# The 16-expert mixture on tokens grouped by expert, in 31 tiles of 128 gathered through DRAM

### Which function is being tuned?

```python
router_logits = x @ router_w.T                       # x (1024, 128), 16 experts
top_vals, top_idx = jax.lax.top_k(router_logits, 2)
weights = jax.nn.softmax(top_vals, axis=-1)
combine = zeros((1024, 16)).at[arange(1024)[:, None], top_idx].set(weights)
for wg, wu, wd, ce in experts:                       # wg, wu (128, 256), wd (256, 128)
    hid = jax.nn.silu(x @ wg) * (x @ wu)
    out = out + ce[:, None] * (hid @ wd)
```

### Which lines change?

The mixture is computed for chosen pairs of token and expert alone. TensorE and VectorE count for each pair its rank in its expert and from that its slot in a list of 31 tiles of 128 slots, each tile of one expert (2048 pairs, up to 15 tiles of padding). GpSimd gathers the token rows of a tile from a copy in DRAM; TensorE transposes them; tokens are now the stationary operand and the weights stream, 512 columns for gate and up together, at an offset that is read into a register. The results go to DRAM, and 16 gathers (two for each of 8 tiles of tokens) bring them back, where VectorE weighs and adds them. All 16 experts' weights, high and low, stay in SBUF; GpSimd splits experts 0 to 7 alone, ScalarE and GpSimd share 8 to 15. Buffers of other stages move to make room, and the 8-expert mixture keeps its form with weights loaded in two turns.

Cut to its core (SyncE, TensorE, ScalarE, VectorE, GpSimd in this order):

```diff
+            for m in range(ROUNDS):
+                n = min(2, TILES - 2 * m)
+                sp.wait_ge(s["y_ready"], DONE["y_ready"] + m + 1)
+                sp.dma_start(y_rows[2 * m * P:(2 * m + n) * P].rearrange("(t p) c -> p t c", t=n),
+                             ys[:, m % 4, 0:n * P].rearrange("p (t c) -> p t c", t=n)).then_inc(y_stored[m % 4], 16)
...
+            pe.wait_ge(s["sel_ready"], DONE["sel_ready"] + 2)
+            rank_half(1, 2).then_inc(s["ranks_mm"], 1)
+            keep_clock(10, 4)
+            pe.wait_ge(s["starts_ready"], DONE["starts_ready"] + 1)
+            for hf in range(2):
+                pe.wait_ge(s["places_ready"], DONE["places_ready"] + hf + 1)
+                for k in range(2):
+                    for t in range(4 * hf, 4 * hf + 4):
+                        m = mm(ps[:, 3, 0:32], places[:, k * NT + t, :], begun[:, k * NT + t, :],
+                               start=(hf == 0 and k == 0 and t == 0), stop=(k == 1 and t == NT - 1))
+            m.then_inc(s["rows_mm"], 1)
+            keep_clock(10, 4)
+            def turn_gathered(g):
+                if g >= 1:
+                    pe.wait_ge(s["xg_split"], DONE["xg_split"] + g)
+                n = min(4, TILES - 4 * g)
+                pe.wait_ge(xg_in[g % 2], 16 * (4 * (g // 2) + n))
+                for j in range(4 * g, 4 * g + n):
+                    m = tr(ps[:, 5, tile(j % 4)], xg[:, j % GATHERS, :], ident)
+                m.then_inc(s["xg_T"], 1)
+            def gate_up2(j):
+                off[j] = pe.value_load(offsets[0:1, j:j + 1], min_val=0, max_val=(E2 - 1) * EW)
+                pe.wait_ge(s["xg_split"], DONE["xg_split"] + j // 4 + 1)
+                pe.wait_ge(s["w2_split"], min(j, E2 - 1) + 1)
+                if j >= 3:
+                    pe.wait_ge(s["hidden"], DONE["hidden"] + j - 2)
+                y, cols = ps[:, 2 + j % 3, :], slice(j % 8 * P, (j % 8 + 1) * P)
+                mm(y, x_hi[:, cols], w2[:, 0, bass.ds(off[j], 2 * FF)], start=True, stop=False)
+                mm(y, x_lo[:, cols], w2[:, 0, bass.ds(off[j], 2 * FF)], start=False, stop=False)
+                mm(y, x_hi[:, cols], w2[:, 1, bass.ds(off[j], 2 * FF)], start=False, stop=True).then_inc(s["gu_mm"], 1)
+            def turn_hidden(j):
+                m_ = j // 2
+                pe.wait_ge(s["hidden"], DONE["hidden"] + j + 1)
+                if j % 2 == 0 and m_ >= 2:
+                    pe.wait_ge(s["hl_ready"], DONE["hl_ready"] + m_ - 1)
+                for f in range(2):
+                    m = tr(ps[:, 6 + m_ % 2, tile(2 * (j % 2) + f)], hid[:, j % 4, f * P:(f + 1) * P], ident)
+                if j % 2 or j == TILES - 1:
+                    m.then_inc(s["hidden_T"], 1)
+            def down2(m_):
+                pe.wait_ge(s["hl_ready"], DONE["hl_ready"] + m_ + 1)
+                if m_ >= 2:
+                    pe.wait_ge(s["y_ready"], DONE["y_ready"] + m_ - 1)
+                n = min(2, TILES - 2 * m_)
+                for t in range(n):
+                    o = off[2 * m_ + t]
+                    for f in range(2):
+                        cols = tile(2 * t + f)
+                        at_ = bass.ds(o + (2 * FF + f * C), C)
+                        mm(ps[:, m_ % 2, t * 2 * P:(t + 1) * 2 * P], hid_hi[:, m_ % 4, cols], w2[:, :, at_],
+                           start=(t == 0 and f == 0), stop=False, skip_group_check=True)
+                        m = mm(ps[:, m_ % 2, t * 2 * P:t * 2 * P + P], hid_lo[:, m_ % 4, cols], w2[:, 0, at_],
+                               start=False, stop=(t == n - 1 and f == 1), skip_group_check=True)
+                m.then_inc(s["y_mm"], 1)
+            turn_gathered(0)
+            pe.wait_ge(s["offsets_ready"], DONE["offsets_ready"] + 1)
+            for j in range(TILES):
+                gate_up2(j)
+                if j >= 2:
+                    turn_hidden(j - 2)
+                if j % 2 and j >= 5:
+                    down2((j - 5) // 2)
+                if j % 4 == 1 and j // 4 + 1 < GROUPS4:
+                    turn_gathered(j // 4 + 1)
...
+            def swish2(j):
+                act.wait_ge(s["gu_mm"], DONE["gu_mm"] + j + 1)
+                if j >= 3:
+                    act.wait_ge(s["hidden"], DONE["hidden"] + j - 2)
+                a(sil[:, j % 3, :], ps[:, 2 + j % 3, 0:FF], ACT.Silu).then_inc(s["gated"], 1)
+            def high_hidden(m_):
+                n = min(2, TILES - 2 * m_) * FF
+                act.wait_ge(s["hidden_T"], DONE["hidden_T"] + m_ + 1)
+                if m_ >= 4:
+                    act.wait_ge(s["y_mm"], DONE["y_mm"] + m_ - 3)
+                a(hid_hi[:, m_ % 4, 0:n], ps[:, 6 + m_ % 2, 0:n], ACT.Copy).then_inc(s["hh_ready"], 1)
+            high_gathered(0)
+            for j in range(TILES):
+                swish2(j)
+                if j % 2 and j >= 3:
+                    high_hidden((j - 3) // 2)
+                if j % 4 == 2 and j // 4 + 1 < GROUPS4:
+                    high_gathered(j // 4 + 1)
...
+            ranks(0, 0)
+            find_places(0)
+            for step in second_half[0:3]:
+                step()
+            choose(1)
+            ranks(1, 2)
+            slots_begin(2)
+            slots_end()
+            find_places(1)
+            rows_of_slots()
+            experts_of_tiles()
+            link(second_half[5]())
...
+            for j in range(TILES):
+                multiply2(j)
+                if j % 2 and j >= 3:
+                    low_hidden((j - 3) // 2)
+                if j % 4 == 2 and j // 4 + 1 < GROUPS4:
+                    low_gathered(j // 4 + 1)
+                if j % 2 == 0 and j >= 6:
+                    results_out((j - 6) // 2)
...
+            def combine2(hf):
+                dve.wait_ge(yg_in[hf], gathered[hf] + 8 * 16)
+                for t in range(4 * hf, 4 * hf + 4):
+                    link(v.scalar_tensor_tensor(t2[:, t, :], yg[:, 0, t, :], rs[:, 7, t:t + 1], t1[:, t, :], ALU.mult, ALU.add))
+                    last = v.scalar_tensor_tensor(t2[:, t, :], yg[:, 1, t, :], rs[:, 8, t:t + 1], t2[:, t, :], ALU.mult, ALU.add)
+                last.then_inc(s["t2_ready"], 1)
+                dve.wait_ge(s["t2_ready"], hf + 1)
...
+            pool.wait_ge(s["xh_stored"], 32)
+            pool.wait_ge(s["rows_ready"], DONE["rows_ready"] + 1)
+            for j in range(TILES):
+                if j >= GATHERS:
+                    pool.wait_ge(s["xg_T"], DONE["xg_T"] + (j - GATHERS) // 4 + 1)
+                g.indirect_dma_start(out=xg[:, j % GATHERS, :], out_offset=None, in_=x_rows,
+                                     in_offset=bass.IndirectOffsetOnAxis(ap=rows_i[:, j:j + 1], axis=0))\
+                    .then_inc(xg_in[j // 4 % 2], 16)
+                if j in (7, 8, 9, 10):
+                    late_low_weights(12 + j - 7)
+            for k in range(4):
+                pool.wait_ge(y_stored[k], 16 + 16 * (ROUNDS // 4))
+            for t in range(NT):
+                for k in range(2):
+                    g.indirect_dma_start(out=yg[:, k, t, :], out_offset=None, in_=y_rows,
+                                         in_offset=bass.IndirectOffsetOnAxis(ap=slot_i[:, k * NT + t:k * NT + t + 1], axis=0))\
+                        .then_inc(yg_in[t // 4], 16)
```

More of the change, by code:

```diff
@@ L15 @@
 BF16 = mybir.dt.bfloat16
+I32 = mybir.dt.int32
 ACT = mybir.ActivationFunctionType
@@ L57 @@
 }
+PAIRS_ALL = 2 * TOK
+TILES = PAIRS_ALL // P + E2 - 1
+ROUNDS = (TILES + 1) // 2
+GROUPS4 = (TILES + 3) // 4
+GATHERS = 8
 OUT_PARTS = (range(0, 4), range(4, NT - 1), range(NT - 1, NT))
@@ L81 @@
 logits gap gap_out factors_ready ce_ready
-w_high w_split x_high x_split ce_T ceT_ready weight gate up silu scaled hid hid_high hid_split down t2T_ready t2_T moe_t_ready
+xh_stored
+w2_split
+w_high w_split x_high x_split ce_T ceT_ready weight gate up silu scaled hid hid_high hid_split down t2_ready
 bq4_ready pick_ready
@@ L93, in hybrid_kernel @@
         s = {n: ctx.enter_context(nc.semaphore(n)) for n in SEMAPHORES}
+        s.update({n: s[earlier] for n, (earlier, _) in LATER.items()})
         x_loaded = [ctx.enter_context(nc.semaphore(f"x_loaded{h}")) for h in range(2)]
-        w_loaded = [ctx.enter_context(nc.semaphore(f"w_loaded{k}")) for k in range(RING)]
+        w2_in = [ctx.enter_context(nc.semaphore(f"w2_in{k}")) for k in range(4)]
+        xg_in = [ctx.enter_context(nc.semaphore(f"xg_in{k}")) for k in range(2)]
+        gathered = [16 * len([j for j in range(TILES) if j // 4 % 2 == k]) for k in range(2)]
+        y_stored = [*x_loaded, s["pack_a_in"], s["pack_b_in"]]
+        w3_in, yg_in = w2_in[0:2], xg_in
+        x_rows = nc.dram_tensor("x_rows", (TOK, C), F32, kind="Internal").ap()
+        y_rows = nc.dram_tensor("y_rows", (TILES * P, C), F32, kind="Internal").ap()
         ps = ctx.enter_context(nc.psum_tensor("ps", [P, 8, BANK], F32))
@@ L198, in hybrid_kernel @@
         zrstd = sb("zrstd", [P, NT])
-        tb = tiled(part(area_d, 0))
         t1 = tiled(flat(x))
```

(168 more changed lines are left out.)

430 lines of the change are left out of this document (247 added, 183 removed).

### What did one profiled run look like?

How to read it: one execution, slowest core, us unless ns; L and a number is a source line. 1 busy time by engine, 2 the same in 40 slices (tenths; PEclk the granted TensorE clock), 3 DMA queues, 4 the chain that set the end, 5 groups by cost and what they waited for, 6 DMA issues and landing times.

```text
span 424.3 us, 6153 instructions
## 1 busy us (share of the span) xinstructions
PE 396.3 (93%) x1936; PEld 288.3 (68%) x1936; DVE 275.7 (65%) x608; ACT 239.7 (56%) x529; POOL 202.6 (48%) x180
## 2 busy tenths in 40 slices
PE   6999888999998779999999999999899998999995
PEld 2453344777877557777777777777677775777773
DVE  3367685556778797566666666656586779656662
ACT  1442445866777735565565475568675263566553
POOL 8500004000013755697598689536135135569754
PEclk8899999999999989999999999999899998999999
DMA  7200000000001300031022013000013000000000
GB/s 256 99 2 1 1 2 0 0 2 2 1 2 41 106 5 1 2 92 56 2 74 74 0 38 105 8 0 2 1 39 98 15 0 2 1 0 2 1 25 25
DMA packets 4860, 12.50 MB, mean 29 GB/s; under 512 B 480, under 2 KB 1504, under 8 KB 4704
## 3 DMA queue, kind: packets, MB, share of 16 engines
q1 hardware_dynamic: 4832, 12.15, 9.1%
HBM read 11.63 MB, written 0.52 MB: 29 GB/s over the span
## 4 chain that ended last, share of the span: by engine, by line
PE 76%; DVE 12%; ACT 5%; issue 3%; DMA 1%; POOL 1%; POOLq 0%; SPq 0%; ACTq 0%; DVEq 0%
PE ps L566 9%; PE ps L568 9%; PE ps L567 9%; PE ps L576 5%; PE ps L463 5%; PE ps L578 5%; PE ps L577 4%; PE ps L698 3%; PE ps L687 3%; PE ps L436 3%; PE ps L453 3%; PE ps L552 2%; DVE area_a L1662 2%; DVE area_a L1667 2%; PE ps L645 2%
## 5 line engine op out<-in xcount | busy, mean ns | idle before, releaser
L1206 POOL TENSOR_TENSOR hid_lo<-area_a,hid_hi 128x512 fp32r<-128x512 f32 x96 | 124.6, 1303 | 67.8 <-ACT hid_hi L1009 67.6
L1662 DVE TENSOR_TENSOR area_a<-ps,area_a 128x512 f32<-128x512 f32 x96 | 66.3, 691 | 67.2 <-ACT area_a L1002 62.0
L1002 ACT ACTIVATE area_a<-ps 128x512 f32<-128x512 f32 x96 | 57.1, 594 | 65.8 <-PE ps L568 65.5
L566 PE MATMUL ps<-x_hi,w_hi 128*128 128x512 f32 x192 | 85.9, 447 | 4.5 <-DVE area_a L1667 4.5
L568 PE MATMUL ps<-x_hi,w_lo 128*128 128x512 f32 x192 | 76.2, 397 | 0.0
L567 PE MATMUL ps<-x_lo,w_hi 128*128 128x512 f32 x192 | 75.5, 393 | 0.0
L1667 DVE TENSOR_TENSOR area_a<-ps,area_a 128x512 f32<-128x512 f32 x96 | 66.4, 691 | 3.8
L1009 ACT ACTIVATE hid_hi<-area_a 128x512 fp32r<-128x512 f32 x96 | 60.0, 625 | 10.8 <-DVE area_a L1667 10.6
L1192 POOL TENSOR_TENSOR w_lo<-w_in,w_hi 128x768 fp32r<-128x768 f32 x24 | 44.1, 1840 | 8.7 <-ACT w_hi L890 6.7
L566 PEld LDWEIGHTS ps<-x_hi,w_hi 128*128 128x128 f32 x192 | 36.9, 192 | 11.5 <-DVE area_a L1667 5.4
L568 PEld LDWEIGHTS ps<-x_hi,w_lo 128*128 128x128 f32 x192 | 36.4, 190 | 8.3
(11 more groups left out here) (265 smaller groups left out, 644.0 us busy)
## 6 DMA issues: line engine op xcount, KB each, us to landing
w_in<-experts_in SPq DMA_DIRECT2D x24, 384.0 KB, 3.0
pack<-pack_in SPq DMA_DIRECT2D x1, 1370.5 KB, 8.3
x<-x_in SPq DMA_DIRECT2D x2, 256.0 KB, 2.9
out<-x SPq DMA_DIRECT2D x2, 256.0 KB, 2.2
pack<-pack_in SPq DMA_DIRECT2D x1, 257.5 KB, 5.1
```

What stands on the lines that cost most here:

```text
L566: mm(bank, w_hi[:, k, cols], x_hi[:, half(half_)], start=True, stop=False)
L1002: a(sil[:, unit % 2, :], ps[:, 2 + 2 * (unit % 2), :], ACT.Silu).then_inc(s["silu"], 1)
L1206: g.tensor_tensor(hid_lo[:, u, :], hid[:, u, :], hid_hi[:, u, :].bitcast(F32), ALU.subtract).then_inc(s["hid_split"], 1)
L1662: v.tensor_tensor(sil[:, u, :], ps[:, 6 + k % 2, :], sil[:, u, :], ALU.mult).then_inc(s["scaled"], 1)
```

### How long did it take before?

| what | value |
|---|---|
| time, median of 3 runs | 426.87 us (423.64 to 466.23) |
| the profiled execution's time | 426.22 us |
| its span in the trace | 424.3 us |
| TensorE busy | 396.3 us (93%), 1936 matmuls |
| VectorE busy | 275.7 us (65%) |
| ScalarE busy | 239.7 us (56%) |
| GpSimd busy | 202.6 us (48%) |
| chain that ended last, by engine | PE 76%, DVE 12%, ACT 5%, issue 3% |
| DMA | 12.50 MB, mean 29 GB/s |

### What did the forecast say?

TensorE was taken to bound the 16-expert mixture. 164 + 56 + 7 + 21 + 10 = 258 us, some 262 with slips, starts the second half's projections about 39 us earlier, the rest staying: 389 us, range 368 to 416.

### What happened to the run time?

Faster: a run takes 8.0% less time than it did.

The kernel takes 391.31 us (389.09 to 393.1), before 425.85 us: a ratio of 0.920 (95% interval 0.912 to 0.929). The profiled execution took 389.09 us, its span is 387.0 us, against 424.3 us.

The account below looks back on a forecast made before the run.

Parts of the forecast that it names:

- The second half's projections: After the 16-expert mixture: start at 258 us, some 262 with slips, about 39 us earlier than 301.07 us.
- 4 us allowed for slips: On the way to the second half's projections: the summed 258 us was raised to some 262 us.
- The first tile: Ahead of the loop: after routing, ranking and four first gathers it starts at 164 us; first expert matmul before: 137.1 us.
- the loop with its drain: Mixture over chosen pairs: 31 tiles at 1.8 us take 56 us, then 5 us of drain.
- the store: Behind the loop, after the drain: storing the results takes 2.2 us.
- the return: Behind the store: 16 gathers take 21 us, then combining, normalising and transposing the second half 10 us.
- the bare estimate of 1.5: Loop, each tile: three 512-column matmuls (0.7 us), three transposes and four narrow down matmuls take 1.5 us.
- the 0.3 us a tile for register offsets and handovers: Loop, each tile: register offsets and handovers raise the estimate from 1.5 to 1.8 us.
- GpSimd's weight splits: On GpSimd: splits of 1.84 us each lie early in its idle time, but for four between gathers.
- A gather at 1.2 us: Return of the results: each of 16 gathers takes 1.2 us, together 21 us; no row priced a gather.
- The chief rival: GpSimd: non-overlapping 3 us gathers make the loop 93 us plus splits, last gathers 48, kernel about 455; chance of slower 0.06.

### Why was the prediction right, and where it missed?

The forecast was 389 us, within 368 to 416; it took 391.3. The main cause is the one forecast: the 16-expert mixture was bound by TensorE, which computed every expert for every token, and now computes 31 tiles of chosen pairs. That the dense mixture was bound by TensorE is read from the trace, where it was busy for 120.44 of 121 us. That the new loop is too is shown by a run: with the gate and up matmuls of each tile issued twice the kernel took 405.6 us, 0.62 us more for each of the 23 tiles whose added work no wait hides. At 1.55 us a tile the 31 tiles are 48 us; the dense mixture had 16 experts x 38 matmuls of 512 columns x 0.23 us, 140 us. So about 92 us of TensorE's time are saved, and 36 arrive. The other 56 us went to work and waits that used to hide beside the matmuls.

That the time came within 2.3 us of the forecast is in part luck. The second half's projections were forecast at 258 us by the sum of the steps, and at 262 us with 4 us allowed for slips; they start at 264.75 us. The first tile came 4.7 us late, the loop with its drain took 2.4 us less, the store 1.4 us more and the return 2.9 us more: misses partly cancelled, and the allowance covered most of the rest.

- **The loop, forecast at 56 us with 5 us of drain:** it took 58.6 us from the first expert matmul to the last store of results, 54.0 us of them up to the last gate and up matmul. The total was near and its parts were not. A steady tile takes 1.55 us, the bare estimate of 1.5; the 0.3 us a tile for register offsets and handovers did not show, for TensorE was busy 31.97 of 32 us in the steady part (with one product a tile instead of three, gaps of 0.3 to 0.5 us stood ahead of the first matmul of seven tiles in a stretch of sixteen). In their place came a wait of 4.65 us for the third group of four gathered tiles and matmuls at half clock (0.43 us from one to the next instead of 0.23) at the loop's start and behind that wait. With the gathers replaced by plain loads, or without the weight splits on GpSimd, the loop took 51.2 and 51.5 us.
- **GpSimd's weight splits, said to lie in idle time but for four between gathers, at no price:** this is the step that failed most plainly. Without those of experts 8 to 15 the kernel took 379.7 us, 11.6 us less. Part of that price comes from four splits that the step took to be harmless: they run from 137.3 to 144.6 us beside the routing, and each time VectorE reaches a scalar operation or a cast from SBUF to SBUF it stands until GpSimd's instruction ends. The cast of 0.17 us took 1.77 us, from 141.11 to 142.88 us, and the split that began at 141.04 us ended at 142.85 us. Four such stops (1.42, 1.17, 1.77 and 3.57 us where 0.35, 0.17, 0.17 and 2.14 are the steps' own) cost 5.1 us on the path to the first gather; without the splits that path was 4.6 us shorter. The Trainium skill, page "SBUF — State Buffer", section "SBUF: two separate sides", says that VectorE's two-port modes and GpSimd take turns at one port pair, held for a whole instruction. By that rule a step that meets a split waits for its end, and the trace agrees (142.88 against 142.85 us). The rest is the loop, 7.2 us shorter without the splits. Moving the four later splits behind the gather of tile 11 moved the wait from the third group to the fourth (4.12 us), and the time stayed near, at 389.1 us: GpSimd's total counts here more than its order.
- **The first tile, forecast at 164 us:** the first expert matmul came at 168.65 us. The difference of 4.65 us is about what those stops of VectorE cost. The forecast gave the steps of this stretch no times of their own, so no single one can be named as mis-sized.
- **A gather at 1.2 us, and 21 us for the 16 gathers back:** a gather is issued every 1.25 us (0.95 us of work and 0.30 us up to the next), and the 16 took 21.4 us from the first issue to the last landing (230.84 to 249.60 us, and 2.6 us to land). The chief rival, gathers of 3 us each and 455 us in all, did not come about. The Trainium skill, page "DMA: Bandwidth & Descriptors", section "Anatomy of one DMA — SWDGE (gpsimd) path", puts the time of one transfer on this path at about 2.0 us and its bytes over 436 GB/s, from which an estimate of 2.15 us follows for a tile of 64 KB. The trace has more: medians of 2.9 us (rows in) and 2.6 us (results back) from issue to landing.
- **The return as 16 gathers and then 10 us of combining, normalising and transposing:** the sum is near, but the path is another one. The last gather lands at 252.2 us, and VectorE begins to combine the second half only at 255.40 us, because the first half's norm, transposes, projections and VectorE's own steps on them come first in the program. So the path holds eight gathers (11.4 us), 13.2 us of the first half's steps and 9.4 us of the second half's, 33.9 us against the forecast 31: the eight gathers that are off the path and the steps that stand in their place are of like size, which is luck. With two plain loads in place of the 16 gathers the kernel took 382.6 us, 8.7 us less, and the second half's combine still started 13.1 us behind the first. The half clock adds to these steps: from 240 to 252 us it was granted throughout, and four transposes took 1.13 us and eight projections 2.09 us, where in the kernel before they took 0.67 and 0.89 us. One step of combining took 1.24 us instead of 0.35 beside a GpSimd operation of 1.31 us.

The gains from leaving out the splits (11.6 us), the gathers of token rows (13.0 us) and the gathers of results (8.7 us) do not add up, since the first two both remove the same 7 us of the loop. Counted once, the stops of VectorE (4.6), the first gathers (4.5), the loop's wait and slow matmuls (7.3) and the return gathers (8.4) make about 25 of the 56 us. The rest, the routing steps at their own speed, the last store and the small steps of combining and normalising with TensorE idle, is read from the trace; no run took it away.

### What carries over to other kernels?

Grouping by expert pays by the matmul time that it drops, less all that becomes serial: measure the routing before the first tile and the return behind the last one as part of the price. Here 92 us were saved and 56 given back. Give each gather the issuing engine's whole step (1.25 us here) and add all else that this engine does; here a reorder of its queue moved the wait and hardly shortened it (4.65 to 4.12 us). Idle time of an engine is not free when a neighbour's short steps on the path must wait for its long instructions.

### What did the runs show of the hardware?

VectorE's scalar operations and casts from SBUF to SBUF stood still beside GpSimd's subtractions, with durations up to ten times their own (0.17 to 1.77 us), while a reduction and an operation with one of its two operands in PSUM, in the same stretch, kept theirs (0.29 and 0.28 us at 139.39 and 139.08 us). Reading a tile's weight offset into a register left no gap on TensorE in the steady loop (31.97 of 32 us busy). TensorE's clock was at its lower level, 1.2 GHz, from 158 to 168 us, although it was busy for 4.49 of the first 4.5 us there; ahead of that, from 154 to 156 us, it was at its higher level, 2.4 GHz, and TensorE was busy for only 0.92 of 2 us.
